# Expert rows that carry their gate weights and token number, and a token table in DRAM that the experts add to

**Profile.** The page is one execution under the profiler, slowest core; times in us unless marked ns, Lnnn a source line. Parts: engine busy times, 40 slices in busy tenths (PEclk is TensorE's granted clock), DMA queues, the critical chain, the costliest instruction groups (busy, mean ns, idle before and its releaser), DMA issues. The chain is left out here.

```text
span 3099.7 us, 49300 instructions
## 1 busy us (share of the span) xinstructions
PE 2534.5 (82%) x14956; PEld 1818.4 (59%) x14956; DVE 1680.0 (54%) x3676; ACT 1309.6 (42%) x3116; POOL 1276.8 (41%) x1450
## 2 busy tenths in 40 slices
PE   4799999967749999539999999999698859999400
PEld 2333333335449999526666666666576659999400
DVE  4556665658834444236666666665276734444223
ACT  1366666621115545315555555566211125455200
POOL 0100000016655556344545454533144555565576
PEclk8899999988879999769999999999899979999755
DMA  2133333212145555311111111100334145555243
GB/s 88 54 107 107 107 108 107 93 55 92 79 141 170 185 174 177 114 46 35 49 36 49 38 46 37 47 22 22 109 107 139 71 133 188 170 182 185 78 126 108
DMA packets 194292, 308.74 MB, mean 100 GB/s; under 512 B 20804, under 2 KB 133447, under 8 KB 194152
## 3 DMA queue, kind: packets, MB, share of 16 engines
q1 hardware_dynamic: 152648, 177.13, 17.7%
q0 software_dynamic: 41504, 129.86, 12.5%
HBM read 153.60 MB, written 117.44 MB: 87 GB/s over the span
## 5 line engine op out<-in xcount | busy, mean ns | idle before, releaser
L1451 POOL TENSOR_SCALAR hb_pr<-hb_pr,hb_rec 128x128 f32<-128x128 f32 (+3 forms) x512 | 262.7, 531 | 380.2 <-DVE hb_rec L1678 379.3
L1607 ACT ACTIVATE hb_pr<-hb_p_s,hb_nmax 128x128 f32<-128x128 f32 (+3 forms) x512 | 265.1, 526 | 244.9 <-DVE hb_nmax L1674 244.9
L629 PE MATMUL ha_p_o<-ha_pt,ha_vt 128*64 128x512 f32 x512 | 275.6, 621 | 0.0
L719 DVE TENSOR_REDUCE ha_nmax<-ha_p_s 128x1 f32<-128x512 f32 x256 | 174.3, 687 | 178.8 <-PE ha_p_s L607 177.3
L564 POOL DMA_DIRECT2D expert_in<-ha_zeros x32 | 28.1, 877 | 462.7 <-ACT ha_pt L660 447.4
L660 ACT ACTIVATE ha_pt<-ha_p_t 128x512 f32<-128x512 f32 x256 | 152.4, 595 | 139.6 <-PE ha_p_t L621 138.3
L1674 DVE TENSOR_REDUCE hb_nmax<-hb_p_s 128x2 f32<-128x256 f32 (+3 forms) x256 | 203.2, 818 | 7.6 <-PE hb_p_s L1526 3.5
L1539 PE MATMUL hb_p_t<-k_ident,hb_pr 128*128 128x128 f32 x1280 | 180.8, 281 | 26.0 <-POOL hb_pr L1451 17.8
L1539 PEld LDWEIGHTS hb_p_t<-k_ident,hb_pr 128*128 128x128 f32 x1280 | 142.8, 142 | 67.8 <-issue 29.5
L621 PEld LDWEIGHTS ha_p_t<-ha_cm,ha_kst 100*128 100x128 f32 x256 | 48.2, 188 | 210.3 <-ACT ha_pt L660 151.9
L907 POOL DMA_INDIRECT expert_in<-mb_h,mb_index x128 | 127.2, 994 | 80.3 <-DVE mb_index L832 41.3
(11 more groups left out here) (380 smaller groups left out, 6817.1 us busy)
## 6 DMA issues: line engine op xcount, KB each, us to landing
ea_w<-in_L_ffn_w SPq DMA_DIRECT2D x96, 256.0 KB
eb_w<-in_L_ffn_w SPq DMA_DIRECT2D x96, 256.0 KB
expert_in<-ha_zeros POOLq DMA_DIRECT2D x32, 640.0 KB, 4.3
ea_xin<-expert_in SPq DMA_DIRECT2D x32, 640.0 KB
expert_out<-ea_y POOLq DMA_DIRECT2D x32, 640.0 KB, 4.2
eb_xin<-expert_in SPq DMA_DIRECT2D x32, 640.0 KB
expert_out<-eb_y POOLq DMA_DIRECT2D x32, 640.0 KB, 4.0
heads_b_out<-hb_o SPq DMA_DIRECT2D x64, 256.0 KB, 2.0
```

The lines of the kernel that those rows point to most:

```text
L629: ins = eng.matmul(p_o[x.p % 2][0:2 * DC, :], vt[buffer(x)][:, t, :], pt[x.p % 2][:, t, :], start=(t == 0), stop=(t == QT - 1))
L719: eng.tensor_reduce(nmax[buffer(x)][:, t:t + 1], p_s[t % 2][:], AX, ALU.max, negate=True).then_inc(max_done, 1)
L1451: ins = eng.tensor_scalar(pr[x.p % 2][:, h, part], pr[x.p % 2][:, h, part], rec[:, t, h:h + 1], 1.0, ALU.mult, ALU.mult)
L1607: ins = eng.activation(pr[x.p % 2][:, h, part], p_s[t % 2][:, h, 0:(t + 1) * P], ACT.Exp, bias=nmax[:, t, h:h + 1], accum_out=sums[:, t, h ...
```

**Timings so far.**

| what | value |
|---|---|
| time, median of 3 runs | 3103.09 us (3096.63 to 3104.45) |
| the profiled execution: time, span | 3101.32 us, 3099.7 us |
| PE (TensorE matmul) busy | 2534.5 us, 82% |
| DVE (VectorE) busy | 1680.0 us, 54% |
| ACT (ScalarE) busy | 1309.6 us, 42% |
| POOL (GpSimd) busy | 1276.8 us, 41% |
| mean granted TensorE clock | 0.907 |
| DMA queue of GpSimd | 41504 packets, 129.86 MB, 12.5% of 16 engines |
| DMA queue of SP and ScalarE | 152648 packets, 177.13 MB, 17.7% of 16 engines |

**Task.**

```python
cap = max(1, int(CAP_FACTOR * N * K / E))          # N 4096 tokens, K 4, E 32: cap 640
w, idx = _gate(xf, wg)                              # 4 experts and 4 weights for each token
fe = idx.reshape(-1)
oh = jax.nn.one_hot(fe, E, dtype=jnp.int32)
pos = (jnp.cumsum(oh, axis=0) * oh).sum(-1) - 1
keep = pos < cap
dest = jnp.where(keep, fe * cap + pos, E * cap)
buf_tok = jnp.full((E * cap + 1,), N, jnp.int32).at[dest].set(tok)[:-1]
buf_w = jnp.zeros((E * cap + 1,), x.dtype).at[dest].set(w.reshape(-1))[:-1]
xe = xp[buf_tok].reshape(E, cap, DIM)
h = silu(einsum('ecd,edh->ech', xe, w1)) * einsum('ecd,edh->ech', xe, w3)
out = einsum('ech,ehd->ecd', h, w2) * buf_w.reshape(E, cap, 1)
y = zeros((N + 1, DIM)).at[buf_tok].add(out.reshape(E * cap, DIM))[:N]
z = silu(xf @ sw1) * (xf @ sw3) @ sw2
return (y + z).reshape(shape)
...
x = x + attn_a(layernorm(x)); x = x + ffn(layernorm(x))
x = x + attn_b(layernorm(x)); x = x + ffn(layernorm(x))
```

**Change tried.** A row of expert_in grows from 256 to 289 words: the token's row, 32 gate weights (zero where the expert wasn't picked) and the token's number. A second DRAM table, token_rows, holds x by token, with 640 spare rows for the slots that stay empty. mix stores x there; each expert reads its weight and the token numbers from its rows, ScalarE scales the expert's output by the weight, and five indirect DMAs of GpSimd with an adding write put its 640 rows on the token rows. The scatter of one expert waits until that of the expert before has landed. In experts the split of w1 and w3 moves from GpSimd to ScalarE (high) and VectorE (low), while that of w2 stays. heads_b loads x from token_rows with plain DMAs, its first head pair starts 8 places in instead of 12, and it refills expert_in with blank rows. collect becomes a copy from token_rows to the output, DRAM to DRAM, on two queues.

```diff
+ROW = D + E + 1
 PICKS = TOPK * QT
 HT = QT // 2
-HPICKS = TOPK * HT
-MIX_CHAIN = 50
...
+            eng.iota(C.token[:], pattern=[[S, B], [P, QT]], base=0, channel_multiplier=1).then_inc(shaped, 1)
...
+def blank_rows(eng, blank, ready):
+
+    eng.memset(blank[:], 0.0).then_inc(ready, 1)
+    eng.wait_ge(ready, 1)
+    eng.iota(blank[:, :, ROW - 1].bitcast(U32), pattern=[[P, CT]], base=TOKENS, channel_multiplier=1).then_inc(ready, 1)
+    eng.wait_ge(ready, 2)
...
-                eng.dma_start(T["xe"].rearrange("(e i p) d -> e p i d", i=CT, p=P)[e], zeros[:]).then_inc(zeros_stored, 16)
-            eng.wait_ge(zeros_stored, 16 * (E + 1))
+                eng.dma_start(T["xe"].rearrange("(e i p) d -> e p i d", i=CT, p=P)[e], blank[:]).then_inc(blank_stored, 16)
...
+    chain.did(eng.tensor_copy(M.weight[:], M.score[:]))
...
-    chain.did(eng.tensor_tensor(by_half(C.weight[:, b, :]), M.best[:].rearrange("p k (h t) -> p k h t", t=HT),
-                                M.rec[:].rearrange("p (h t) -> p h t", t=HT).unsqueeze(1).to_broadcast([P, TOPK, 2, HT]), ALU.mult))
+    eng.wait_ge(M.picked_ready, b + 1)
+    chain.step(eng.tensor_tensor(M.weight[:], M.weight[:], M.picked[u][:], ALU.mult))
+    chain.did(eng.tensor_tensor(M.h2[u][:, :, D:D + E], M.weight[:], bc(M.rec[:], E), ALU.mult))
+    chain.did(eng.tensor_copy(M.h2[u][:, :, ROW - 1].bitcast(U32), C.token[:, b, :]))
...
-    chain.step(eng.tensor_scalar(by_half(C.slot[:, b, :]), M.dest[:].rearrange("p (k h t) -> p k h t", k=TOPK, t=HT),
-                                 float(SLOTS), None, ALU.min))
...
+                if x := item(2):
+                    wait_apart(eng, C, z_done, (x.n + 1) * 2)
+                    eng.dma_start(T["xs"][0:TOKENS, :].rearrange("(b t p) d -> b p t d", t=QT, p=P)[x.n], C.x[:, x.n, :, :]).then_inc(x_stored, 16)
...
+                    wait_apart(eng, C, x_psum[i], used)
+                    wait_apart(eng, C, meta_done[i], used * 2)
+                    eng.dma_start(xin[i][:], T["xe"].rearrange("(e i p) d -> e p i d", i=CT, p=P)[e]).then_inc(rows_loaded[i], 16)
...
+            def weights_high(x):
+                eng.wait_ge(rows_loaded[x.p % 2], (uses(x) + 1) * 48)
+                wait(eng, up_psum, x.n * NU - NU)
+                wait(eng, w13_split[1 - x.p % 2], uses(x) + (x.p % 2))
+                eng.activation(w13s[x.p % 2][0][:], w13[x.p % 2][:], ACT.Copy).then_inc(w13_high, 1)
...
-                eng.activation(y[x.p][:, tiles[0]:tiles[-1] + 1, :].rearrange("p i d -> p (i d)"),
-                               p_y[:, 0:len(tiles) * D], ACT.Copy).then_inc(y_ready, 1)
+                    wait(eng, stored[x.p % 2], uses(x) * (CT * 16))
+                for j, i in enumerate(tiles):
+                    ins = eng.activation(y[x.p % 2][:, i, :], p_y[:, j * D:(j + 1) * D], ACT.Copy, scale=weight[x.p][:, i:i + 1])
+                ins.then_inc(y_ready, 1)
...
+                if item(0):
+                    weights_high(item(0))
...
+            def placed(x):
+                eng.wait_ge(rows_loaded[x.p % 2], (uses(x) + 1) * 48)
+                wait(eng, stored[x.p % 2], (uses(x) - 1) * (CT * 16))
+                eng.tensor_copy(token[x.p][:], xin[x.p % 2][:, :, ROW - 1].bitcast(U32)).then_inc(meta_done[x.p % 2], 1)
+                eng.tensor_copy(weight[x.p][:], xin[x.p % 2][:, :, D + x.n]).then_inc(meta_done[x.p % 2], 1)
+
+            def weights_low(x):
+                eng.wait_ge(w13_high, x.n + 1)
+                eng.tensor_tensor(w13s[x.p % 2][1][:], w13[x.p % 2][:], w13s[x.p % 2][0][:].bitcast(F32),
+                                  ALU.subtract).then_inc(w13_split[x.p % 2], 1)
...
+                    placed(item(0))
...
+                if item(0):
+                    weights_low(item(0))
...
-                    eng.dma_start(T["ye"][0:SLOTS, :].rearrange("(e i p) d -> e p i d", i=CT, p=P)[x.n], y[x.p][:]).then_inc(stored[x.p], 16)
-                if x := item(0):
-                    split(x, w13[x.p], w13s[x.p], rows_loaded[x.p], (x.turn + 1) * 48, up_psum, x.n * NU - NU, w13_high, w13_split[x.p])
+                    wait_apart(eng, C, stored[1 - x.p % 2], (uses(x) + x.p % 2) * (CT * 16))
+                    for i in range(CT):
+                        eng.indirect_dma_start(T["xs"], bass.IndirectOffsetOnAxis(ap=token[x.p][:, i:i + 1], axis=0),
+                                               y[x.p % 2][:, i, :], None, bounds_check=TOKENS + CAP - 1, oob_is_err=True,
+                                               compute_op=ALU.add).then_inc(stored[x.p % 2], 16)
                 if x := item(1):
-                    split(x, w2[x.p], w2s[x.p], w2_loaded[x.p], (x.turn + 1) * 16, y_psum, x.n * NG - NG, w2_high, w2_split[x.p])
+                    split(x, w2[x.p % 2], w2s[x.p % 2], w2_loaded[x.p % 2], (uses(x) + 1) * 16, y_psum, x.n * NG - NG, w2_high, w2_split[x.p % 2])
...
-def collect(nc, C, T):
...
+def store(nc, C, T):
+        rows_stored, others_stored = sp.sem("rows_stored"), sp.sem("others_stored")
         block = stack.enter_context(nc.Block())
+        src = T["xs"][0:TOKENS, :].rearrange("(b r) d -> b r d", b=B)
+        out = T["out"]
 
         @block.sync
+            for b in range(0, B, 2):
+                eng.dma_start(out[b], src[b]).then_inc(rows_stored, 16)
+            eng.wait_ge(rows_stored, B // 2 * 16)
+
+        @block.scalar
+        def _(eng):
+            for b in range(1, B, 2):
+                eng.dma_start(out[b], src[b]).then_inc(others_stored, 16)
+            eng.wait_ge(others_stored, B // 2 * 16)
...
-    HEAD = 12
+    HEAD = 8
...
+            def load(unit):
+                rows = T["xs"][0:TOKENS, :].rearrange("(u t p) d -> u p t d", t=HT, p=P)[unit]
+                eng.dma_start(C.x[:].rearrange("p b (h t) d -> p (b h) t d", t=HT)[:, unit, :, :], rows).then_inc(x_loaded, 16)
+
+            load(0)
...
+            with eng.Fori(1, B * 2) as unit:
+                wait_apart(eng, C, x_loaded, unit * 16)
+                load(unit)
+            eng.wait_ge(x_loaded, B * 2 * 16)
...
-            def gather(y, part):
-                if part == 0:
-                    wait_apart(eng, C, index_ready, unit(y) + 1)
-                    wait_apart(eng, C, added, unit(y) * HPICKS)
-                for c in range(part * HPICKS // 2, (part + 1) * HPICKS // 2):
-                    eng.indirect_dma_start(rows[:, c, :], None, T["ye"], bass.IndirectOffsetOnAxis(ap=index[:, c:c + 1], axis=0),
-                                           bounds_check=SLOTS, oob_is_err=False).then_inc(gathered, 16)
+            def refill(x):
+                e = x.turn * (R // 2) + x.p // 2
+                eng.dma_start(T["xe"].rearrange("(e i p) d -> e p i d", i=CT, p=P)[e], blank[:]).then_inc(blank_stored, 16)
...
-                if (y := item(3)) and u % TURN == 3:
-                    norm.gpsimd(eng, C, unit(y))
+                if (x := head(1)) and x.p % 2 == 0:
+                    refill(x)
...
-            def residual_sum(y, k):
...
-            def addressed(y):
...
-    T["xe"] = nc.dram_tensor("expert_in", (SLOTS, D), F32, kind="Internal").ap()
-    T["ye"] = nc.dram_tensor("expert_out", (SLOTS + 1, D), F32, kind="Internal").ap()
+    T["xe"] = nc.dram_tensor("expert_in", (SLOTS, ROW), F32, kind="Internal").ap()
+    T["xs"] = nc.dram_tensor("token_rows", (TOKENS + CAP, D), F32, kind="Internal").ap()
...
-        collect(nc, C, T)
+        store(nc, C, T)
...
```

More of the change, by code:

```diff
@@ L846, in mix @@
         oT = [sp.sb(f"oT{i}", [P, KO, S]) for i in range(R)]
-        h2 = [sp.sb(f"h2_{i}", [P, QT, D]) for i in range(R)]
+        M.h2 = h2 = [sp.sb(f"h2_{i}", [P, QT, ROW]) for i in range(R)]
+        M.weight = sp.sb("weight", [P, QT, E])
         h2t = sp.sb("h2t", [P, DK, S])
@@ L883, in _, with slot @@
                 eng.dma_start(wo_rows[:], T["w_o"].rearrange("(k p) h d -> p k (h d)", p=P)).then_inc(wo_loaded, 16)
[L884 to L887, removed]
+            def slot(u, item):
+                if y := item(0):
+                    wait_apart(eng, C, y_psum[y.p], y.turn)
                     if attention == "a":
-                        src = L.ut[:, b, :, :]
+                        src = L.ut[:, y.n, :, :]
                     else:
-                        src = T["ot"].rearrange("(b g) p q -> b p g q", g=PAIRS)[b]
-                    eng.dma_start(oT[u][:], src).then_inc(oT_loaded[u], 16)
+                        src = T["ot"].rearrange("(b g) p q -> b p g q", g=PAIRS)[y.n]
+                    eng.dma_start(oT[y.p][:], src).then_inc(oT_loaded[y.p], 16)
+                if x := item(2):
+                    wait_apart(eng, C, z_done, (x.n + 1) * 2)
+                    eng.dma_start(T["xs"][0:TOKENS, :].rearrange("(b t p) d -> b p t d", t=QT, p=P)[x.n], C.x[:, x.n, :, :]).then_inc(x_stored, 16)
+            pipeline(eng, B, R, 2, slot)
             for u in range(R):
                 eng.wait_ge(oT_loaded[u], B // R * 16)
-            if attention == "b":
```

(118 more changed lines are left out.)

77 lines of the change are left out of this document (34 added, 43 removed).

**Estimate beforehand.** Bounds taken: GpSimd's gathers in collect, gather waits at heads_b's start, TensorE in experts. Gains 150 + 45 + 10 less 68 (38 splits, 20 last scatters, 10 mix) give 137 us, so 2966 us, range 2890 to 3055.

**Effect.** The kernel now needs 4.2% less time.

The kernel takes 2969.8 us, median of 4 runs (2963.57 to 2973.03), beside 3100.64 us (3096.63 to 3104.45) for the kernel before: a ratio of 0.9576, 95% interval 0.9554 to 0.9597, or 131 us less. The profiled execution has a span of 2962.0 us, 137.7 us less than that of before.

What follows compares the result with a forecast made beforehand.

Steps and rivals of the forecast that it cites:

- The end stage: From the last expert to the end: a 4.2 MB copy, 21 to 33 us, replaces GpSimd's gathers, 190 us; 150 us less.
- The start of heads_b: Start of heads_b: plain loads replace eight gathers per half batch, head start 8 places instead of 12; 45 us less.
- The rest of heads_b: heads_b after its start: without gathers and residual sums it gains perhaps 10 us.
- The price in experts: Experts: moved splits on ScalarE and VectorE add 0.6 us for each of 64 experts, 38 us.
- tails: Ends of the two experts stages: the last scatters add 20 us.
- too much feared in mix: mix: three more VectorE steps for each batch add 10 us.
- A scatter costs GpSimd 0.99 us: Experts: five indirect DMAs, at 0.99 us a scatter and its gap, take 6.7 us of GpSimd an expert.
- The cycle is five scatters plus a landing of 4 to 5 us: Experts: 6.7 us of scatters plus the landing make about 11.5 us; w2's 2 us split hides in the landing.
- It ties with TensorE: Experts: the scatter cycle of about 11.5 us equals TensorE's expert of about 11.6 us.
- 0.6 us an expert come from the moved splits: Experts: moved splits sit on ScalarE and VectorE between steps TensorE waits for; 38 us over 64 experts.
- The way to the other side: Experts: slow adding writes set a 15 us cycle, 218 us more, about 3147 us; chance of slower 0.10.

**Why the prediction was right, and where its steps were off.**

**The main cause.** The kernel became faster, 2969.8 us from 3100.6, where 2966 us was forecast. The reason is that the rows of the experts no longer come back through indirect gathers of GpSimd that nothing hides. At the end 128 gathers, one each 1.34 us, and what surrounds them took 191.6 us after the last expert's store; the copy took 26.2 us, 165.4 us less. That the number of gathers set this time was tested: with every second gather left out and all of VectorE's adds kept, the kernel before took 3018.8 us beside 3098.5 us, 79.7 us less where 64 times 1.34 us is 86 us. This was the mechanism that the prediction named.

**The end stage was taken as 150 us less and was 165.** The copy's 4.2 MB were put at 21 to 33 us from the 126 to 199 GB/s seen in 40 us stretches of the kernel before. Those rates were what the stages asked for; the copy alone moved more. The DMA view of the last 22 us (40 slices of 0.55 us):

```profile
DMA  0000000000097497982999999937965974000000
GB/s 0 0 0 0 0 0 0 0 0 0 0 655 298 179 477 298 656 298 119 477 357 298 358 358 298 417 119 238 477 179 179 417 298 179 0 0 0 0 0 15
DMA packets 257, 4.20 MB, mean 191 GB/s; under 512 B 128, under 2 KB 128, under 8 KB 128
```

Packets move in 23 slices, 12.7 us, which is 330 GB/s; the rest of the 26.2 us is the last scatter, its landing and the barrier ahead of the copy, and the close.

**The start of heads_b was taken as 45 us less and was 41.6.** The forecast had each half batch wait for eight gathers, and it did. Before, a half batch took 20.4 us until the next was turned (first transposes at 1328.95 and 1349.33 us), eight gathers being 10.5 us of it. After, the timeline shows them 5.4 us apart:

```profile
1355.10 1.09 PE L1573 MATMUL hb_p_t<-k_ident,hb_hn 128*128 128x128 f32 x4 [38.70 <-DVE hb_hn L394]
...
1360.52 1.11 PE L1573 MATMUL hb_p_t<-k_ident,hb_hn 128*128 128x128 f32 x4 [4.33 <-DVE hb_hn L394]
```

28 us came between the first transpose and the first scores (49.9 to 21.9 us) and 13.6 us ahead of it. That the head start fell from 12 places to 8 was not tried by itself; it follows from the shorter path, which needs no places for gathers and sums. The rest of heads_b gave 4.7 us where 10 was guessed.

**The price in experts was taken as 38 us and was 48, with tails of 29.5 us for 20.** That the sum came out within 4 us is in part luck, as such misses nearly cancel: 15 us too little gained at the end and 14 us too much feared in mix (10 us forecast, none measured: from the last scores to the next experts stage 332.5 became 328.2 us, with the added VectorE steps, where VectorE was busy 188 us of 320), against 20 us too little for experts with their tails and 9 us too much gain in heads_b. Step by step:

- *A scatter costs GpSimd 0.99 us.* Wrong. That is a plain scatter of 128 rows; one that adds takes 1.565 us. With its 0.3 us to the next, five are 9.3 us instead of the 6.7 us forecast (0.99 us and the gap of 0.3 us would be 6.5). This was the term that was mis-sized most. With plain writes in their place (the adding left out) a scatter took 0.98 us and the kernel 2936.1 us.
- *The cycle is five scatters plus a landing of 4 to 5 us, with the split of w2 hidden in the landing.* Right in its parts, but as the kernel runs another wait covers it. GpSimd waited only 3.6 us for landings in 320 us: between the scatters of two experts stands the split, whose cast and subtraction take 1.58 and 1.29 us in the mean, and in the first half of a stage about 1 us of idle time until ScalarE's output is there. With ScalarE's cast of w1 and w3 moved back, the cycle that was forecast showed: 7.5 us from the first to the last of an expert's five scatters, and 4.7 us from there to the first of the next, 12.2 us, with 22.5 us of GpSimd's waits for landings in the same window. The landing was about as long as forecast and the scatters too cheap, so this chain stands above the 11.73 us of TensorE and not level with it.
- *It ties with TensorE, and 0.6 us an expert come from the moved splits.* Near in number: 0.78 us in the mean over a stage (12.35 us over 11.56). Most of it is indeed the moved splits, by the order of work on ScalarE: the cast of w1 and w3 stands ahead of the output that TensorE waits for. The timeline of ScalarE in the kernel after shows it, the cast of 1.05 us and right behind it the output:

```profile
2604.72 0.74 ACT L1207 ACTIVATE eb_hid_hi<-eb_hid 128x640 fp32r<-128x640 f32 x1 [0.65 <-DVE eb_hid L1249]
2605.37 1.05 ACT L1202 ACTIVATE eb_w_hi<-eb_w 128x1024 fp32r<-128x1024 f32 x1
2606.32 0.81 ACT L1215 ACTIVATE eb_y<-eb_p_y,eb_weight 128x256 f32<-128x256 f32 x2
2607.03 0.43 ACT L1190 ACTIVATE eb_act<-eb_p 128x320 f32<-128x320 f32 x1
2608.93 0.84 ACT L1215 ACTIVATE eb_y<-eb_p_y,eb_weight 128x256 f32<-128x256 f32 x2 [1.47 <-PE eb_p_y L1120]
```

TensorE's weight load waits 0.65 us for that output in the first half of a stage, and an expert follows the one before by 12.4 us instead of 11.73. In the second half it waits 0.88 us, and the interval is 12.6 us. There VectorE waits 0.4 us for a landing before it copies the token numbers, and what follows on VectorE and ScalarE comes later:

```profile
2607.19 0.30 PEld L1120 LDWEIGHTS eb_p_y<-eb_w_hi,eb_hid_hi 128*128 128x128 f32 x2 [0.65 <-ACT eb_y L1215]
...
2714.08 0.50 DVE L1260 COPY eb_token<-eb_xin 128x5 uint32<-128x5 uint32 x1 [0.43 <-DMA token_rows<-eb_y,eb_token]
...
2719.15 0.30 PEld L1120 LDWEIGHTS eb_p_y<-eb_w_hi,eb_hid_hi 128*128 128x128 f32 x2 [0.88 <-ACT eb_y L1215]
```

So two limits stand at nearly the same height, ScalarE's order at 12.4 us and the chain of adding scatters at 12.2 to 12.3 us. Moving the cast behind the first output and the third gate, to where ScalarE waits 1.47 us, gave 2953.3 us; plain scatters alone gave 2936.1 us; both together gave 2895.9 us, with TensorE at 40.0 of 40 us again. Of an expert's mean time the single edits save 0.2 and 0.1 us, the pair 0.7 us; of the kernel's 17 and 34 us, the pair 74. While one limit stands, taking the other away shows little, and about half of the 34 us are the shorter tails.

**The way to the other side did not happen.** It was that the adding write lands slowly, so that the chain of scatters sets a cycle of 15 us for an expert and the time ends about 3147 us. Behind 6.7 us of scatters that takes a landing of about 8 us. Where the landing showed (ScalarE's cast moved), it was 4.7 us from the start of the last scatter to the first of the next expert, and the cycle 12.2 us. A cycle of that length lay near for another reason, GpSimd's own time. With the split of w1 and w3 put back on GpSimd an expert took 14.95 us and the kernel 3133.8 us beside 3094.0 us for the kernel before (one run each): slower. So moving that split in the same change was needed for the gain.

**The wait between scatters belongs to the change.** The Trainium skill, DMA: Bandwidth & Descriptors, Rules for kernel authors, says that an accumulating DMA reads its destination and writes it later with nothing holding the bytes in between, and that one waits for the earlier DMA's semaphore. No run here leaves the wait out, since that would be a race. What the wait costs GpSimd is in the traces: 3.6 us in 320 us in the kernel after, and 22.5 us once ScalarE's cast was moved. The Trainium skill, DMA: Bandwidth & Descriptors, Anatomy of one DMA, puts most of a DMA's fixed cost of about 2 us at the receipt of the write. The traces agree in size, with 2.4 us in the median from issue to landing for the plain scatters of mix in the kernel before; which part of it is the receipt no run here shows.

What stays open: plain writes shorten the scatter's instruction and also lower the DMA share from 0.8 to 0.5 to 0.6, and no run parts the two in the 34 us. Why a landing is waited for in the second half of a stage and not in the first isn't known: there the fourth scatter of an expert takes 2.0 us and the cast behind the last 1.9 us, and GpSimd has no idle time but its 0.3 us gaps.

**What to carry to other kernels.**

Indirect DMAs cost the issuing engine per instruction, so count them and ask under what they hide: 128 gathers with nothing beside them cost 170 us, and 160 dearer ones in each of two TensorE-bound stages, together with the splits moved to make room for them, cost 39 us a stage with the tails. When work moves to an engine of a pipelined stage, add up that engine's whole cycle (here 9.3 us of scatters and 3 us of split against 11.73 us of TensorE) and look at where in the other engines' order the displaced work lands. Two limits of one height hide each other: test them one by one and together before judging either.

**What the runs showed of the hardware that was not expected.**

- An indirect scatter of 128 rows of 1 KB held GpSimd for 0.98 us as a plain write and 1.565 us as an adding one, with the rest of the kernel unchanged.
- A DRAM to DRAM copy of 4.2 MB in eight DMAs on two queues moved 330 GB/s while it ran, beside 199 GB/s in 40 us of the experts stage of the kernel before.
- The same cast of 128 x 512 on GpSimd took 1.2 to 1.9 us right behind adding scatters and 0.66 us behind plain ones, where the subtraction after it took 2.0 to 2.2 us instead of 1.29: the recorded times of neighbours on GpSimd shift against each other. Their sum, 2.5 to 2.9 us in the means of the four runs, moves less than either.
